# One chunk of expert tiles for each group, and second biases added on TensorE

## The edit

Each of the first seven groups becomes a chunk of its own, so that there are seven chunks of 15 tiles (105 in 28 quads) instead of five of 15, 15, 23, 23 and 15 (91 in 24 quads). Periods 2 to 7 do 15 tiles each, and 15 are left for the time behind period 7; the gathers and the final sums move with them. The second biases leave `wall` and the staged rows: VectorE splits them once into three bf16 parts, which go through DRAM into a tile of three partitions, and TensorE begins the second product of each tile with a matmul of a row of ones and these parts. VectorE then empties the bank with a plain copy. The numbers of a chunk's experts are read into TensorE's registers at the end of a period instead of before the chunk's first tile.

```diff
-B2_AT, B1_AT, W2_AT = H, H + D, H + D + HB
+B1_AT, W2_AT = H, H + HB
...
-CHUNKS = ((0,), (1,), (2, 3), (4, 5), (6,))
+CHUNKS = ((0,), (1,), (2,), (3,), (4,), (5,), (6,))
...
-PLAN = ((0, 0, 0, 0), (0, 0, 0, 0), (4, 4, 4, 3), (4, 4, 4, 3), (0, 0, 0, 0), (4, 0, 4, 4), (4, 0, 4, 3), (4, 4, 4, 0))
+PLAN = ((0, 0, 0, 0), (0, 0, 0, 0), *((4, 4, 4, 3),) * 6)
...
-STAGED_EARLY = (1, 3, 4)
+STAGED_EARLY = (1, 2, 3, 4, 5, 6)
...
-GATHERS = ((), (), (), (0,), (1,), (), (), (2, 3), (4, 5, 6))
-FINALS = {(4, 1): 0, (5, 2): 1}
-FINALS_BEHIND = {68: 2, 75: 3, 90: 4, 93: 5, 96: 6}
+GATHERS = ((), (), (), (0,), (1,), (2,), (3,), (4,), (5, 6))
+FINALS = {(4, 1): 0, (5, 1): 1, (6, 1): 2, (7, 1): 3}
+FINALS_BEHIND = {97: 4, 105: 5, 110: 6}
...
-        wst = sb("wst", [P, RING, Q, WALL])
+        wst = sb("wst", [P, RING, Q, W2_AT])
...
-            sp.dma_start(wall[:, :, B2_AT:B1_AT],
-                         b2[0:E, :].rearrange("e d -> (e d)").partition_broadcast(P).rearrange(
-                             "p (e d) -> p e d", e=E)).then_inc(in_b2, 16)
+            sp.wait_ge(b2_split, 1)
+            sp.dma_start(b2_thirds.rearrange("m e d -> e m d"), b2_parts[:]).then_inc(b2_stored, 16)
...
+            sp.wait_ge(b2_stored, 16)
+            sp.dma_start(b2_stack[:], b2_thirds).then_inc(b2_stacked, 16)
...
-                    nc.vector.tensor_tensor(yq[:, q % RING, 0:size, :], y_ps[:, 0:size * D].rearrange("p (j d) -> p j d", j=size),
-                                            wst[:, q % RING, 0:size, B2_AT:B1_AT], ALU.add).then_inc(y_taken, 1)
+                    nc.vector.tensor_copy(yq[:, q % RING, 0:size, :].rearrange("p j d -> p (j d)"),
+                                          y_ps[:, 0:size * D]).then_inc(y_taken, 1)
...
+            def split_b2():
+
+                dve.wait_ge(in_b2_rows, 16)
+                nc.vector.tensor_copy(b2_parts[:, 0, :], b2_rows[:]).then_inc(b2_step, 1)
+                dve.wait_ge(b2_step, 1)
+                nc.vector.tensor_tensor(b2_rest[:], b2_rows[:], b2_parts[:, 0, :], ALU.subtract).then_inc(b2_step, 1)
+                dve.wait_ge(b2_step, 2)
+                nc.vector.tensor_copy(b2_parts[:, 1, :], b2_rest[:]).then_inc(b2_step, 1)
+                dve.wait_ge(b2_step, 3)
+                nc.vector.tensor_tensor(b2_parts[:, 2, :], b2_rest[:], b2_parts[:, 1, :], ALU.subtract).then_inc(b2_split, 1)
...
+                    second = wall[:, bass.ds(experts[unit.chunk][unit.tile], 1), W2_AT:WALL].rearrange("p e n -> p (e n)")
+                    bias = b2_stack[:, bass.ds(experts[unit.chunk][unit.tile], 1), :].rearrange("p e n -> p (e n)")
+                    mine = y_ps[:, unit.place * D:(unit.place + 1) * D]
+                    if u == 0:
+                        pe.wait_ge(b2_stacked, 16)
+                    mm(mine, ones_bf[0:3, :], bias, stop=False)
                     for hb in range(HB):
-                        last = mm(y_ps[:, unit.place * D:(unit.place + 1) * D], relu[:, u % 2, hb, 0:P],
-                                  staged[:, hb * D:(hb + 1) * D], start=hb == 0, stop=hb == HB - 1)
+                        last = mm(mine, relu[:, u % 2, hb, 0:P], second[:, hb * D:(hb + 1) * D], start=False,
+                                  stop=hb == HB - 1)
...
@@ the loop over the periods on TensorE
                 ffn(p, 3)
                 if p != DENSE:
                     counts_of(p)
+                if p:
+                    learn_experts(p - 1)
             ffn(G, 0)
```

More of the change, by code:

```diff
@@ L73 @@
 LAST_QUAD = [max(q for q, quad in enumerate(QUADS) if quad.chunk == c) for c in range(len(CHUNKS))]
-PLAN = ((0, 0, 0, 0), (0, 0, 0, 0), (4, 4, 4, 3), (4, 4, 4, 3), (0, 0, 0, 0), (4, 0, 4, 4), (4, 0, 4, 3), (4, 4, 4, 0))
+PLAN = ((0, 0, 0, 0), (0, 0, 0, 0), *((4, 4, 4, 3),) * 6)
 WARM = (10, 10, 8, 16)
 SLOT_COUNT = len(WARM)
-STAGED_EARLY = (1, 3, 4)
-W2_STAGED = ()
-GATHERS = ((), (), (), (0,), (1,), (), (), (2, 3), (4, 5, 6))
-FINALS = {(4, 1): 0, (5, 2): 1}
-FINALS_BEHIND = {68: 2, 75: 3, 90: 4, 93: 5, 96: 6}
-BIAS_T, BIAS_MM = 84, 87
+STAGED_EARLY = (1, 2, 3, 4, 5, 6)
+GATHERS = ((), (), (), (0,), (1,), (2,), (3,), (4,), (5, 6))
+FINALS = {(4, 1): 0, (5, 1): 1, (6, 1): 2, (7, 1): 3}
+FINALS_BEHIND = {97: 4, 105: 5, 110: 6}
+BIAS_T, BIAS_MM = 96, 99
 def units_of(period, slot):
@@ L144, in adaln_block @@
         h_slots = [nc.dram_tensor(f"h_slots{i}", (SLOTS, D), F32, kind="Internal").ap() for i in range(2)]
+        b2_thirds = nc.dram_tensor("b2_thirds", (3, E, D), BF16, kind="Internal").ap()
         y_slots = [nc.dram_tensor(f"y_slots{c}", (TILES[c] * P, D), F32, kind="Internal").ap()
@@ L153, in adaln_block @@
         b2_rows = sb("b2_rows", [E, D])
+        b2_rest = sb("b2_rest", [E, D])
+        b2_parts = sb("b2_parts", [E, 3, D], BF16)
+        b2_stack = sb("b2_stack", [3, E, D], BF16)
         column_data = sb("column_data", [P, COLUMNS])
@@ L253, in adaln_block @@
         rows_ps = {"b": bank_b, "c": bank_c, "y": y_ps}
-        in_columns, in_rows, in_wmod_a, in_wmod_b, in_watt, in_w1, in_w2, in_b2, in_b2_rows = sems(
-            "in_columns in_rows in_wmod_a in_wmod_b in_watt in_w1 in_w2 in_b2 in_b2_rows")
+        in_columns, in_rows, in_wmod_a, in_wmod_b, in_watt, in_w1, in_w2, in_b2_rows, b2_step, b2_split, b2_stored, b2_stacked = sems(
+            "in_columns in_rows in_wmod_a in_wmod_b in_watt in_w1 in_w2 in_b2_rows b2_step b2_split b2_stored b2_stacked")
         in_x = [sem(f"in_x{g}") for g in range(G)]
@@ L349, in stage @@
                 quad, r = QUADS[q], q % RING
-                width = WALL if quad.chunk in W2_STAGED else W2_AT
                 if q >= RING:
@@ L358, in stage @@
                 for i, e in enumerate(experts[quad.chunk][quad.first:quad.first + quad.size]):
-                    sp.dma_start(wst[:, r, i, 0:width], wall[:, bass.ds(e, 1), 0:width].rearrange("p e n -> p (e n)")).then_inc(
+                    sp.dma_start(wst[:, r, i, :], wall[:, bass.ds(e, 1), 0:W2_AT].rearrange("p e n -> p (e n)")).then_inc(
                         w_loaded[r], 16)
@@ L374, in _ @@
             sp.wait_ge(in_w2, 16)
-            sp.wait_ge(in_b2, 16)
             sp.wait_ge(b1_placed, 1)
@@ L903, in _ @@
             make_rows()
+            split_b2()
             dve.wait_ge(pool_const, 13)
@@ L1142, in start_chunk @@
                     if UNITS[u].tile == 0:
-                        learn_experts(UNITS[u].chunk)
                         transpose_rows(UNITS[u].quad)
             def learn_experts(c):
[L1147 to L1151, removed]
+                pe.wait_ge(experts_known, c + 1)
+                _, experts[c] = nc.values_load_multi_w_load_instructions(
+                    tile_expert[0:1, c, 0:TILES[c]], engines=(mybir.EngineType.PE,),
+                    min_val=0, max_val=E - 1, skip_runtime_bounds_check_because="a count of 0 to 7 experts")
             def ffn(period, slot_no):
@@ L1155, in ffn @@
                     if not (UNITS[u].tile == 0 and period < G and slot_no == 0):
-                        if UNITS[u].tile == 0:
-                            learn_experts(UNITS[u].chunk)
                         for q in prefetched(u):
```

## The program it belongs to

```python
h = layernorm(x) * (1 + ca) + sa
x = x + ga * attention(h)                 # q, k, v, a projections; scores masked; num / denom
h = layernorm(x) * (1 + cb) + sb
logits = h @ Wg.T + bg
w, idx = top_k(logits, 2);  w = softmax(w)
hid = relu(einsum('td,ehd->eth', h, W1) + b1)
y = einsum('eth,eoh->eto', hid, W2) + b2
x = x + gb * sum over e of comb[t, e] * y[e, t]
```

## Baseline

| | |
|---|---|
| median of three runs | 303.94 us (302.74 to 304.65) |
| profiled execution | 301.66 us, span 299.9 us |
| mean granted TensorE clock | 0.948 |
| TensorE matmul busy | 240.3 us (80%) |
| VectorE, ScalarE, GpSimd busy | 153.2, 137.9, 130.9 us |
| chain that ended last | TensorE 48%, issue 12%, GpSimd 12%, VectorE 10%, ScalarE 8%, DMA 7% |
| bytes moved by DMA | 50.42 MB |

### One profiled run, no edit

One profiled execution on the slowest core, in us unless ns is written; L12 is line 12 of the kernel. 1 busy time (PEld: TensorE's weight loads), 2 busy tenths in 40 slices (PEclk: granted clock), 3 DMA queues, 4 the chain that ended last, 5 costly groups with the idle time before them and its releaser, 6 DMA issues.

```text
span 299.9 us, 5123 instructions
## 1 busy us (share of the span) xinstructions
PE 240.3 (80%) x1605; PEld 201.7 (67%) x1605; DVE 153.2 (51%) x643; ACT 137.9 (46%) x365; POOL 130.9 (44%) x150
## 2 busy tenths in 40 slices
PE   5849997889979989770698698937987769999992
PEld 5436867669858876650677676827876759967762
DVE  3666787754446547971254576143115240155364
ACT  2322433446654762640157544522666346565350
POOL 6100248364001553777721037753667505774600
PEclk9997999999999999997599899986999789999999
DMA  6699913494690241421996113129988973332311
GB/s 196 231 310 380 302 62 114 160 311 146 217 328 16 71 105 37 149 79 44 285 322 205 35 56 139 52 69 340 315 283 253 356 230 100 90 108 73 84 35 36
DMA packets 55851, 50.42 MB, mean 168 GB/s; under 512 B 4729, under 2 KB 51217, under 8 KB 55825
## 3 DMA queue, kind: packets, MB, share of 16 engines
q1 hardware_dynamic: 47424, 40.17, 41.2%
q0 software_dynamic: 3584, 7.35, 8.4%
q10 hardware_dynamic: 4816, 2.58, 3.1%
HBM read 17.20 MB, written 14.89 MB: 107 GB/s over the span
## 4 chain that ended last, share of the span: by engine, by line
PE 48%; issue 12%; POOL 12%; DVE 10%; ACT 8%; DMA 7%; SPq 2%; POOLq 0%; DVEq 0%; ACTq 0%
PE y L952 18%; PE hidden L952 14%; POOL h_slots L438 10%; DMA xg<-h_slots 4%; PE bank_b L952 3%; DMA h_slots<-h,slot 2%; ACT xn L509 2%; PE bank_e L952 2%; ACT h2T L487 2%; PE bank_c L1077 2%; PE bank_a L952 2%; PE bank_d L952 2%; ACT relu L552 2%; DVE yq L792 2%; PE bank_c L952 2%
## 5 line engine op out<-in xcount | busy, mean ns | idle before, releaser
L952 PE MATMUL y<-wall,relu 128*128 (+1 forms) x484 | 78.2, 293 | 16.2 <-ACT relu L552 11.0
L952 PEld LDWEIGHTS y<-wall,relu 128*128 128x128 f32 x484 | 65.0, 197 | 29.2 <-issue 27.3
L438 POOL DMA_INDIRECT h_slots<-h,slot x56 | 56.2, 1004 | 52.4 <-issue 31.8
L552 ACT ACTIVATE relu<-hidden,wst 128x128 f32<-128x128 f32 x182 | 56.9, 368 | 39.7 <-PE hidden L952 38.4
L450 POOL DMA_INDIRECT yg<-y_slots,slot x56 | 54.4, 972 | 32.7 <-issue 18.9
L952 PE MATMUL hidden<-xgT,wst 128*128 128x128 f32 x364 | 58.2, 286 | 0.7 <-issue 0.7
L952 PEld LDWEIGHTS hidden<-xgT,wst 128*128 128x128 f32 x364 | 50.5, 202 | 1.1 <-issue 0.9
L792 DVE TENSOR_TENSOR yq<-y,wst 128x512 f32<-128x512 f32 (+1 forms) x24 | 15.8, 660 | 63.9 <-PE y L952 63.9
L426 POOL TENSOR_TENSOR rstd<-var_eps,half_power 128x4 f32<-128x4 f32 x8 | 8.3, 1036 | 46.5 <-DVE var_eps L625 46.5
L956 PE MATMUL hidden<-ident 128*128 128x128 f32 x147 | 19.8, 288 | 1.4 <-POOL ident L393 1.4
L956 PEld LDWEIGHTS hidden<-ident 128*128 128x128 f32 x147 | 17.9, 149 | 1.4 <-POOL ident L393 1.4
(11 more groups left out here) (145 smaller groups left out, 381.3 us busy)
## 6 DMA issues: line engine op xcount, KB each, us to landing
wst<-wall SPq DMA_DIRECT2D x91, 193.0 KB, 3.1
xg<-h_slots SPq DMA_DIRECT2D x19, 256.0 KB, 3.9
y_slots<-yq SPq DMA_DIRECT2D x19, 256.0 KB, 3.5
h_slots<-zeros SPq DMA_DIRECT2D x2, 1536.0 KB, 10.6
x_all<-x_dram SPq DMA_DIRECT2D x8, 256.0 KB, 8.0
rows<-gate_rows SPq DMA_DIRECT2D x8, 256.0 KB, 8.1
out_dram<-x_all ACTq DMA_DIRECT2D x7, 256.0 KB, 2.3
wall<-w1t_dram SPq DMA_DIRECT2D x1, 1024.0 KB, 6.2
```

The lines of the kernel that those rows point to most:

```text
L438: nc.gpsimd.indirect_dma_start(h_slots[c % 2], bass.IndirectOffsetOnAxis(ap=slot[:, g, j, k:k + 1], axis=0), h2[:, g % 4, j, :], None).the ...
L552: last = nc.scalar.activation(relu[:, u % 2, hb, 0:P], ps[:, hb * P:(hb + 1) * P], ACT.Relu, bias=staged[:, hb:hb + 1])
L952: return nc.tensor.matmul(dst, lhsT, rhs, start=start, stop=stop)
```

## Timing with the edit

Change in run time: +5.1%.

The kernel after takes 322.47 us (317.64 to 325.46) against 304.29 us for the kernel before in the same runs: 1.051 times the time, 95% interval 1.034 to 1.068. The profiled execution of the kernel after took 322.33 us with a span of 320.6 us, 20.7 us above the old span.

The account below looks back on a forecast made before the run. TensorE was taken to bound the kernel from the third period: 288.7 us from old intervals and tail, plus 14 us of biases less 4 in waits, less 3 for clock, plus 1 for GpSimd, plus 4.0 span to median: 300.5 us, range 289 to 313.

Parts of the forecast that it names:

- TensorE bounds the kernel: From the third period on, TensorE sets the time, except where the old plan leaves it without work (15.8 us of scattered-row waits).
- The price of a bias: On TensorE, each of 105 bias matmuls of 128 columns costs an estimated 0.13 us, 14 us in all.
- way to slower: The short bias does not cover the f32 weight load behind it: 0.25 us each instead of 0.13, about 312 us.
- Part of the biases fills waits for the relu: Of the 14 us of bias matmuls on TensorE, 4 us fill waits for the relu.
- 28.7 us as the price of every period: Five intervals of 28.7 us each, from the mark of period 2 at 74.1 us to that of period 7.
- Eight tiles fewer behind period 7: Up to the dense experts, the old 46.5 us shrink by eight tiles (22 instead of 30) at 1.3 us each.
- The steadier clock gives back 3 us: TensorE's granted clock, 0.82 for a stretch after the old waits, becomes steadier, which saves some 3 us.
- The small terms: VectorE's eviction copy lies beside the path; GpSimd's extra gathers and scatters cost 1 us; the median stands 4.0 us above span.

## Review

### Why the prediction was wrong

The main cause of the measured loss is the bias matmul on TensorE: with the one instruction left out the changed kernel took 298.5 us, 0.985 times the kernel before; with it 322.5 us, 1.051 times. That is 6.7% of the time, about 20 us (24 by the medians), or 0.19 to 0.23 us for each of 105 tiles. The other way round, the kernel before with only its second biases moved into bias matmuls, its chunks and plan as they were, took 3.8% more. The seven chunks by themselves, with the biases staged and added by VectorE as before, took 304.9 us, 0.9% more.

The time lies 22 us above the forecast of 300.5 us. The forecast let the biases cost 10 us (14 us, of which 4 vanish in waits); by the medians they cost 24 us, which is 14 of the 22. Its other terms alone make 290.5 us, where the changed kernel without the bias matmul took 298.5 us: the remaining 8.

**TensorE bounds the kernel: right.** In the changed kernel TensorE holds 68% of the chain that ended last, and is busy for 29.5 to 29.8 us of periods of 32.3 to 33.2 us at the full clock. The long waits for scattered rows, 17.1 us before, are gone from the list of its waits.

**The price of a bias: the failing step.** The prediction took 0.13 us, about a quarter of what it had read for a bias of 512 columns (0.47 us), and so scaled by columns a price of which most is not in the columns. The trace shows 0.26 us more between neighbouring tiles; over all tiles it is 0.19 to 0.23 us. The first tile after each wait for the relu pays only 0.15 to 0.17 us, and some of the rest shortens another wait (below). One bias matmul for four or three tiles together, with the same columns in all, brought the time down from 322.5 to 304.8 us, and there 384 columns took 0.25 us up to the next product where 128 took 0.15 us. The prediction had named this as its way to slower, a short bias that does not cover the weight load behind it, at 0.25 us each, but gave the kernel 312 us for it, since the other terms were too small as well.

The rows of TensorE's weight loads of the changed kernel show where the fixed part may lie:

```profile
105.33 0.09 PEld L965 LDWEIGHTS y<-b_stack,ones_bf 3*128 3x128 bf16 x1
105.48 0.52 PEld L965 LDWEIGHTS y<-wall,relu 128*128 128x128 f32 x4
```

The load of the row of ones takes 0.09 us although it has three rows, and the f32 load of the tile's own rows starts 0.15 us behind it. The Trainium skill, page "TensorE: Matmul & The Clock Gate", section "LDWEIGHTS (loading the stationary operand)", says that the time of a load goes by its columns and not by its rows; the trace agrees to about a tenth: 90 ns for 3x128 and 98 to 101 ns for 128x128 in bf16 in the kernel before. Which part of the price is the bias's own load, which the exposed load behind it and which the change from f32 to bf16 was not told apart.

**Part of the biases fills waits for the relu: wrong.** The prediction let 4 us vanish in these waits. They are 11.7 us without the bias matmul and 11.4 us with it; in TensorE's order the bias comes after the wait, so the wait only moved ahead of the bias. Another wait did shrink: that for ScalarE's `xn`, the second normalisation, from 7.6 to 5.7 us.

**28.7 us as the price of every period: too small.** The marks of the periods are here TensorE's transposes of the second normalisation, as in the prediction. The 28.7 us were read from an interval in which no final sums ran, and taken five times from the mark of period 2 to that of period 7, 143.5 us. Without the bias matmul the changed kernel takes 148.0 us there, and with it 163.1 us: 15.1 us for 75 biases, 0.20 us each. The first of the intervals without the bias takes 28.8 us and the next three 30.1 to 30.4 us. In those, ScalarE weighs gathered rows between the relus and the second normalisation. ScalarE's timeline of the kernel without the bias:

```profile
134.73 0.63 ACT L553 ACTIVATE relu<-hidden,wst 128x128 f32<-128x128 f32 x2 [0.38 <-PE hidden L965]
135.24 1.27 ACT L534 ACTIVATE part<-yg,share 128x128 f32<-128x128 f32 x4
136.41 1.64 ACT L510 ACTIVATE xn<-x_all,shift,rstd 128x128 f32<-128x128 f32 x4
138.79 0.57 ACT L488 ACTIVATE h2T<-bank_d,mod 128x256 f32<-128x256 f32 x1 [0.75 <-PE bank_d L1030]
```

The 1.27 us for `part` lie straight ahead of `xn`, for which TensorE waits 1.1 us in that interval and not at all in the one without final sums. With seven chunks and the biases staged as before, the five intervals take 158.2 us, 14.7 more than forecast: there the gain of the even plan was lost. Some of it is this wait for `xn`, some the waits for nothing that the profile shows, at the ends of the periods, where the program reads the experts' numbers into registers (11.2 us, one of 3.6 us), some a granted clock of 0.90 to 0.94 in three of those intervals.

**Eight tiles fewer behind period 7: nearly right in size, but hidden by the bias.** With the biases staged the way from the mark of period 7 to the dense experts took 38.0 us, forecast 36.1. With the bias matmul it took 45.3 us, with 22 biases and a lower clock.

**The steadier clock gives back 3 us: not seen.** The mean granted clock was 0.957 in the profiled execution and 0.948 before, but the four executions of the changed kernel spread from 0.937 to 0.968 and those of the kernel before from 0.925 to 0.960. From the mark of period 2 to that of period 6 it was 1.00, but in the tail of the changed kernel TensorE waited 1.7 us for VectorE, and the clock then stood at its lower level of 1.2 GHz (0.50 granted) through the whole stretch from 275 to 280 us.

**The small terms.** That the eviction lies beside the path was right. GpSimd, for which the prediction added 1 us, holds 2% of the chain after 12% before. The 4.0 us from span to median were too much: they set a median of 303.94 us against the span of an execution that took 301.66 us, and in both profiled executions the time is 1.7 to 1.8 us above the span.

### What to carry to other kernels

On an engine that is the bottleneck, price a small instruction by what it does to the spacing of its neighbours, and look for the part of the price that does not shrink with its size: 128 columns of bf16 in a stream of f32 products cost some 0.2 us, 105 times, and one matmul of 384 or 512 columns about as much. Ask as well what the replaced work cost. The add inside VectorE's eviction cost nothing (690 ns with it, 689 ns as a plain copy); the kernel that stages the biases and adds them took 6.4 us more than the one without any, and for this the add is not the reason. When the length of one period is used for others, check that the period had all the work that the others will have.

### What was unexpected of the hardware

The bias of three rows and 128 columns lengthened a tile by 0.26 us inside a run of tiles, twice the estimate of 0.13 us, and three times its columns added only 0.10 us to the way from the bias to the products behind it (0.25 us for 384 columns, 0.15 us for 128).
